# Graph attention and expert FFN on one core: slots two turns sooner, four experts' weights during the last sums, step owners on 128 partitions

### What does this kernel compute?

```python
# 6250 nodes of 256 values, 206250 edges sorted by dst (self loops included)
h = einsum('nf,fhd->nhd', layernorm(x), W)                       # 8 heads of 32
e = leaky_relu(a_src[src] + a_dst[dst], 0.2)                     # per edge and head
e_exp = exp(e - segment_max(e, dst)[dst])
x = x + relu(segment_sum(h[src] * alpha, dst) + bias)            # alpha: e_exp over its sum per dst
y = layernorm(x)
topk_vals, topk_idx = top_k(y @ gate_w + gate_b, 2)              # 2 of 16 experts
h = relu(y @ w1[e] + b1[e])                                      # 256 -> 512
moe = sum_k softmax(topk_vals)[k] * (h @ w2[e] + b2[e])          # 512 -> 256
x = x + layernorm(y + moe) * gamma + beta
```

### Which lines change?

The last turns of attend are peeled from the loop, and the turn two ahead of the last (near) computes the first part's slots in place of the last turn. ScalarE issues the loads of the weights of experts 0 to 3 in the last turn, to places of the arena that are free by then; places are rotated by five for that. The owner of each step is found with the step number on the partitions, summed over the experts, and turned to one row by two transposes on TensorE. SyncE loads the first two steps' rows before the owners are known, and b1 has a semaphore of its own.

```diff
+LOAD = 4
+TURN = 5
+WX = 2 * D * F // P
+assert TURN * WX >= W * TROW and (TURN + LOAD) * WX <= 2 * W * TROW
...
+def weights_at(arena):
+    both = arena[:, 0:X * WX].rearrange("p (x r) -> p x r", x=X)
+    return (both[:, :, 0:WX // 2].rearrange("p x (c f) -> p x c f", c=DC),
+            both[:, :, WX // 2:WX].rearrange("p x (c d) -> p x c d", c=FC))
...
-            with eng.Fori(1, half) as k:
-                k = k.with_bounds(min_val=1, max_val=MAXW // 2 - 3)
-                body(2 * k, 0, k, False)
-                body(2 * k + 1, 1, k, False)
-            body(2 * half, 0, half, True)
+            with eng.Fori(1, eng.snap(half - 1)) as k:
+                k = k.with_bounds(min_val=1, max_val=MAXW // 2 - 4)
+                body(2 * k, 0, k, False, False)
+                body(2 * k + 1, 1, k, False, False)
+            body(2 * half - 2, 0, half - 1, False, True)
+            body(2 * half - 1, 1, half - 1, False, False)
+            body(2 * half, 0, half, True, False)
...
-                if final:
+                if near:
                     nc.vector.sem_inc(part_steps, 1)
                     dve.wait_ge(part_lengths, 1)
                     find_slots(nc, Steps(dve, part_steps, 2), ps_part, 0.0, pick, rank, 0, PART, slot=slot, **part
                                ).then_inc(part_slots, 1)
+                if final:
                     add_sums(j, p, k)
...
+                if final:
+                    act.wait_ge(group_summed, NG * j)
+                    nc.scalar.sem_inc(act_went, 1)
+                    w1_sb, w2_sb = weights_at(arena)
+                    for e in range(LOAD):
+                        nc.scalar.dma_start(w1_sb[:, e + TURN, :, :], w1[e, :, :].rearrange("(c p) f -> p c f", p=P)).then_inc(weights_early, 16)
+                        nc.scalar.dma_start(w2_sb[:, e + TURN, :, :], w2[e, :, :].rearrange("(c p) d -> p c d", p=P)).then_inc(weights_early, 16)
                 if later:
                     gate_exp(j - 1)
                 if final:
                     spread(j, p)
                     gate(j)
                     gate_exp(j)
+                    act.wait_ge(weights_early, 32 * LOAD)
...
-                if final:
+                if near:
                     pe.wait_ge(part_steps, 2)
                     nc.tensor.matmul(ps_part, ones_b[:], chosen[:, 0, :], start=True, stop=True).then_inc(part_lengths, 1)
+                if final:
                     gate_turn(j, p)
...
-            sp.wait_ge(owners_ready, 1)
...
-            stepping(nc.sync, step, part_1, first_xy, lambda i, p, k: load_xy(i + AHEAD, (p + AHEAD) % RING))
+            for s in range(2):
+                step(s, s, lambda lag: s >= lag)
+            sp.wait_ge(owners_ready, 1)
+            stepping(nc.sync, step, part_1, first_xy, lambda i, p, k: load_xy(i + AHEAD, (p + AHEAD) % RING), begun=2)
...
-            dve.wait_ge(iota_made, 1)
-            for g in range(2):
-                steps.settle()
-                steps.do(nc.vector.tensor_tensor(through[:], iota_fb[:].unsqueeze(2).to_broadcast([1, CAP, X]),
-                                                 ends[0:1, g * X:(g + 1) * X].unsqueeze(1).to_broadcast([1, CAP, X]), ALU.is_ge))
-                steps.settle()
-                steps.do(nc.vector.tensor_reduce(owner_f[:, g, :], through[:], AX.X, ALU.add))
+            dve.wait_ge(places_made, 1)
+            for i in range(2):
+                steps.do(nc.vector.tensor_scalar(ended[:, i, :], ends[:], block_at[:, i:i + 1], 0.0, ALU.is_le, ALU.add,
+                                                 accum_out=owner_col[:, i:i + 1]))
             steps.settle()
-            steps.do(nc.vector.tensor_tensor(owner_f[:, 0, :], owner_f[:, 0, :], owner_f[:, 1, :], ALU.add))
-            steps.settle()
-            steps.do(nc.vector.tensor_scalar(owner_i[:], owner_f[:, 0, :], float(2 * X - 1), None, ALU.min))
+            nc.vector.sem_inc(owners_found, 1)
+            dve.wait_ge(owners_turned, 1)
+            steps.do(nc.vector.tensor_scalar(owner_i[:], ps_down[0][0:1, 0:2 * P], float(2 * X - 1), None, ALU.min))
...
-            for e in range(LOAD):
-                load_weights(e)
...
-            pe.wait_ge(small_loaded, 64)
+            pe.wait_ge(owners_found, 1)
+            for i in range(2):
+                done = nc.tensor.transpose(ps_down[0][0:1, i * P:(i + 1) * P], owner_col[:, i:i + 1], ident[:])
+            done.then_inc(owners_turned, 1)
+            pe.wait_ge(b1_loaded, 16)
```

More of the change, by code:

```diff
@@ L568, in attend @@
     queue_in, queue_out = g["queue_in"], g["queue_out"]
-    bias, gate_w, gate_b = (g[k] for k in ("bias", "gate_w", "gate_b"))
+    bias, gate_w, gate_b, w1, w2 = (g[k] for k in ("bias", "gate_w", "gate_b", "w1", "w2"))
     ident, upper, ones_b, iota_x, iota_n, one, eps, arena, bank, pair = (
@@ L582, in attend @@
     POST_STEPS = 9
-    GATE_STEPS = 15
+    GATE_STEPS = 16
     at = [0]
@@ L666, in attend @@
         zeros_made = sem("zeros_made")
+        weights_early = sem("weights_early")
         filled = sem("filled")
@@ L743, in windows @@
             half = pairs_of(eng)
-            body(0, 0, 0, False)
-            body(1, 1, 0, False)
-            with eng.Fori(1, half) as k:
-                k = k.with_bounds(min_val=1, max_val=MAXW // 2 - 3)
-                body(2 * k, 0, k, False)
-                body(2 * k + 1, 1, k, False)
-            body(2 * half, 0, half, True)
+            body(0, 0, 0, False, False)
+            body(1, 1, 0, False, False)
+            with eng.Fori(1, eng.snap(half - 1)) as k:
[5 more added lines that the diff above has]
+            body(2 * half, 0, half, True, False)
         block = ctx.enter_context(nc.Block())
@@ L776, in store_xy, with load @@
                 after(sp, xy_stored[1 - p], stored)
+                nc.sync.sem_inc(sp_went, 1)
                 b = block_of(sp, j)
                 sp.dma_start(xy[bass.ds(b * P, P), :], xy_out[:, p, :]).then_inc(xy_stored[p], 16)
-            def load(j, p, k, final):
+            def load(j, p, k, final, near):
                 if not final:
@@ L844, in _, with gather @@
             nc.gpsimd.sem_inc(pool_filled, 1)
-            def gather(j, p, k, final):
+            def gather(j, p, k, final, near):
                 slots = pool.value_load(plan[0:1, 1, bass.ds(j, 1)], min_val=LEAST_SLOTS + 1, max_val=W)
@@ L1055, in gate_rank @@
                 steps.settle()
-                assert steps.n == GATE_STEPS, steps.n
+                assert steps.n == GATE_STEPS - 1, steps.n
+                nc.vector.sem_inc(gate_steps, 1)
             a3 = acc[:, 0:D].rearrange("p (h d) -> p h d", h=H)
@@ L1097, in normalise, with attend_window @@
                                         ALU.add, ALU.mult).then_inc(y_ready, 1)
-            def attend_window(j, p, k, final):
+            def attend_window(j, p, k, final, near):
                 q, k_last, k_next = 1 - p, k - 1 + p, k + p
@@ L1407, in experts @@
     pick, share, rank, chosen, slot = (g[k] for k in ("pick", "share", "rank", "chosen", "slot"))
-    LOAD = 4
     STAGES = 2
@@ L1425, in sem @@
             return ctx.enter_context(nc.semaphore(name))
-        w1_sb = arena[:, 0:X * DC * F].rearrange("p (x c f) -> p x c f", x=X, c=DC)
-        w2_sb = arena[:, X * DC * F:X * (DC * F + FC * D)].rearrange("p (x c d) -> p x c d", x=X, c=FC)
+        w1_sb, w2_sb = weights_at(arena)
         b1_cols = sb("b1_cols", [P, X * FC])
@@ L1433, in experts @@
         beta_b = sb("beta_b", [P, D])
-        iota_fb = sb("iota_fb", [1, CAP])
+        block_at = sb("block_at", [P, 2])
+        ended = sb("ended", [P, 2, 2 * X])
+        owner_col = sb("owner_col", [P, 2])
         row_x = sb("row_x", [P, 2 * X])
@@ L1441, in experts @@
         picked = sb("picked", [P, NB, X])
-        owner_f = sb("owner_f", [1, 2, CAP])
-        owner_i = sb("owner_i", [1, CAP], I32)
-        owner = sb("owner", [1, CAP], I32)
+        owner_i = sb("owner_i", [1, 2 * P], I32)
+        owner = sb("owner", [1, 2 * P], I32)
         totals = sb("totals", [1, 3], I32)
@@ L1457, in experts @@
         final = arena[:, X * (DC * F + FC * D):][:, 0:RING * D].rearrange("p (r d) -> p r d", r=RING)
-        through = taken[0:1, :, :, :].rearrange("o r c d -> o (r c d)").bitcast(BF16)[:, 0:CAP * X].rearrange("o (j x) -> o j x", x=X)
         y_ring = final
@@ L1468, in experts @@
         small_loaded = sem("small_loaded")
-        weights_loaded = [sem(f"weights_loaded{i}") for i in range(X // LOAD)]
+        b1_loaded = sem("b1_loaded")
+        owners_found = sem("owners_found")
+        owners_turned = sem("owners_turned")
+        weights_loaded = {i: sem(f"weights_loaded{i}") for i in range(1, X // LOAD)}
         weights_ready = sem("weights_ready")
-        iota_made = sem("iota_made")
+        places_made = sem("places_made")
         lengths_ready = sem("lengths_ready")
@@ L1503, in experts, with stepping @@
         ps_down = [bank[4], bank[5]]
```

(27 more changed lines are left out.)

### What does the profiler show before the change?

One profiled execution on the slowest core, in us unless ns is written; L12 is line 12 of the kernel. 1 busy time (PEld: TensorE's weight loads), 2 busy tenths in 40 slices (PEclk: granted clock), 3 DMA queues, 4 the chain that ended last, 5 costly groups with the idle time before them and its releaser, 6 DMA issues. The chain is left out here.

```text
span 2906.7 us, 60657 instructions
## 1 busy us (share of the span) xinstructions
PE 1888.9 (65%) x16605; PEld 1551.4 (53%) x16606; DVE 1759.1 (61%) x4758; ACT 1404.1 (48%) x2753; POOL 1768.1 (61%) x1883
## 2 busy tenths in 40 slices
PE   5446666656666666665666665666567039999890
PEld 4335455545455555554554554555455038998780
DVE  5447767767676776776777676677677121113626
ACT  2425445545554554554555454455453016666762
POOL 0377777777777777777777777777772733003405
PEclk9667687778777777777877877877778569999995
DMA  4455656556566655656656565665662484225636
GB/s 163 159 153 178 194 185 200 169 184 202 167 202 189 187 182 189 203 171 189 202 176 191 183 188 181 190 196 169 189 203 69 147 305 157 70 69 155 203 96 182
DMA packets 227868, 507.96 MB, mean 175 GB/s; under 512 B 43004, under 2 KB 145258, under 8 KB 221278
## 3 DMA queue, kind: packets, MB, share of 16 engines
q0 software_dynamic: 89088, 250.06, 30.1%
q1 hardware_dynamic: 102384, 218.29, 21.5%
q10 hardware_dynamic: 36236, 38.13, 3.7%
HBM read 420.51 MB, written 87.46 MB: 175 GB/s over the span
## 5 line engine op out<-in xcount | busy, mean ns | idle before, releaser
L852 POOL DMA_INDIRECT arena<-table,idx x1639 | 1555.3, 949 | 539.1 <-issue 484.3
L1298 PE MATMUL bank<-arena 128*128 128x264 f32 x3528 | 1022.7, 446 | 59.5 <-issue 59.0
L1298 PEld LDWEIGHTS bank<-arena 128*128 128x128 f32 x3528 | 752.3, 223 | 210.6 <-issue 62.1
L1006 DVE TENSOR_TENSOR arena<-arena,bank 128x1024 f32<-128x1024 f32 x441 | 513.7, 1209 | 9.0 <-DVE end_lo L954 4.7
L1202 ACT ACTIVATE apart<-arena 128x512 f32<-128x512 int32 x441 | 307.0, 717 | 48.7 <-DMA arena<-dst_pad 18.0
L1620 POOL DMA_INDIRECT taken<-queue_out,slot x98 | 99.9, 1019 | 360.1 <-DVEq L1731 213.0
L1210 ACT ACTIVATE arena<-apart,one 128x512 bf16<-128x512 f32 x441 | 302.5, 706 | 0.0
L1191 ACT CAST arena<-to_node_b 128x512 f32<-128x512 bf16 x441 | 240.5, 615 | 120.4 <-PE bank L1298 109.7
L1267 PE MATMUL bank<-ident,a_src 128*96 128x128 f32 x147 | 52.7, 358 | 372.6 <-DVE a_src L933 372.6
L922 DVE TENSOR_TENSOR to_node_b<-arena,bank 128x1536 bf16<-128x1536 f32 x150 | 262.0, 1749 | 12.3 <-DVE end_lo L954 9.9
L1688 DVE TENSOR_TENSOR rows_out<-bank,b_b 128x256 f32<-128x256 f32 x114 | 48.4, 424 | 351.9 <-DMA queue_out<-rows_out 326.3
(11 more groups left out here) (271 smaller groups left out, 2564.3 us busy)
## 6 DMA issues: line engine op xcount, KB each, us to landing
arena<-dst_pad SPq DMA_DIRECT2D x49, 2304.0 KB
arena<-table,idx POOLq DMA_INDIRECT x1639
queue_in<-zeros SPq DMA_DIRECT2D x49, 384.0 KB, 3.7
arena<-in_L_ffn_w_dram ACTq DMA_DIRECT2D x32, 512.0 KB, 11.2
rows_in<-queue_in SPq DMA_DIRECT2D x114, 128.0 KB
queue_out<-rows_out ACTq DMA_DIRECT2D x114, 128.0 KB
queue_out<-zeros SPq DMA_DIRECT2D x49, 256.0 KB, 4.5
xy<-xy_out SPq DMA_DIRECT2D x49, 256.0 KB
```

What stands on the lines that cost most here:

```text
L852: nc.gpsimd.indirect_dma_start(rows[p][:, s, :], None, table[:, :], bass.IndirectOffsetOnAxis(ap=idx[:, p, s:s + 1], axis=0)).then_inc(row ...
L1006: nc.vector.tensor_tensor(r, r, prob[:, s, :].unsqueeze(3).to_broadcast([P, GS, H, HD]), ALU.mult).then_inc(weighted, 1)
L1298: done = nc.tensor.matmul(ps_sum, to_node[:, s, :], rows[p][:, s, :], start=(s == 0), stop=(s == W - 1))
```

### What were the times without the change?

| what | before |
| --- | --- |
| time, median of 3 runs | 2906.76 us (2904.91 to 2913.85) |
| profiled execution: its own time, its span | 2908.53 us, 2906.7 us |
| TensorE busy, its granted clock over the span | 1888.9 us (65%), 0.783 |
| VectorE, ScalarE, GpSimd busy | 1759.1, 1404.1, 1768.1 us |
| DMA moved | 507.96 MB, 175 GB/s |

### What was predicted before the run?

The prediction took the scatter, waiting for the slots, as the path to the experts' part, and full DMA engines as the bound in its head: 2907 - 35 - 11 = 2861 us, 2846 to 2877 in 8 of 10 cases.

### Did it help?

New time over old: 0.9835, so faster.

The changed kernel takes 2859.1 us (median of 4 runs, 2858.53 to 2861.59) against 2906.68 us: a ratio of 0.9835, with a 95% interval of 0.9823 to 0.9848, or 47.6 us less. The profiled execution took 2858.53 us, with a span of 2856.7 us; 50.0 us less than the span before.

A forecast was written before the change was run, and what follows sets the result against it.

The forecast's parts named there:

- That the scatter is the path: Between last sums and expert loop: GpSimd idled 56.72 us for the slots, then scattered 58 row groups until 2330.5; experts opened 2341.3.
- The first scatter near 2215, 42 us sooner, held by the y load and 5 us of slot work ahead of it: Before the experts: slots found two turns sooner, GpSimd then held by gathers and SyncE's first y load; first scatter 42 us sooner.
- 7 us lost to the early weights beside the scatter: During the scatter: 4 MB of early weights share the DMA engines, two scatters about 4 us instead of 2.55; 7 us back.
- 35 were forecast: Before the experts' part: net gain of 35 us, from a first scatter 42 us sooner less 7 us for the early weights.
- 11 us in the head, since only 4 MB fewer go through full DMA engines: Experts' part, 2341 to 2411: DMA engines full at 370 GB/s, so 4 MB less is worth 11 us, not 15 to 20.
- a wait that simply goes: Start of the experts' part: the wait for the owners, which came 12.9 us in, at 2354.2, was forecast to go.
- After 2411 nothing changes: Experts' part after 2411: TensorE runs back to back, and nothing there changes.
- The other side: Last gates and scatter: ScalarE's eight weight issues, up to 4.7 us each, eat all the gain; about 2910 us; no separate chance given.
- near 2273 as forecast: Before the experts' part: VectorE's last gate work was to end near 2273, ahead of the scatter's end near 2296.

### Why was the prediction right, and which step missed?

The main cause of the 47.6 us is the earlier finding of the first part's slots. GpSimd had been waiting 56.72 us for them, and behind that wait stood 58 scatters in a row, on which the experts' part opens. With the early weights and the owners both put back and only the slots still sooner (in the new form of the loop and with the weights' new places) the kernel took 2866.2 us against 2906.9, 40.7 us less; with the slots alone put back it took 2894.6, 35.5 us more than the change, and the experts opened at 2339.3 us instead of 2297.3. The rest comes from a head of the experts' part shortened from 69.3 to 58.5 us.

**That the scatter is the path** (it was said that TensorE had nothing to do from 2268 to 2341 because the scatter ran late): right. The first scatter moved from 2256.8 to 2209.4, and the opening followed it from 2341.3 to 2297.3. In all eight kernels measured GpSimd's next part opens 11.8 us behind the last scatter's start. The four with early slots opened the experts at 2298.5 us on average, the four with late slots at 2339.2, or 40.7 us apart.

**The first scatter near 2215, 42 us sooner, held by the y load and 5 us of slot work ahead of it:** right in the holder and in the 5 us. The wait did end with the y load, which was issued at 2206.4 (2207.8 before). VectorE's timeline shows the slot work paid in full in its turn, between the last copy of gathered rows and the add of the turn's sums (start, duration, and in brackets the idle time ahead). First the kernel before:

```profile
2172.50 0.21 DVE L933 COPY a_src<-arena 128x96 f32<-128x96 f32 x1 [8.22 <-DMA arena<-table,idx]
...
2187.10 0.43 DVE L1071 TENSOR_TENSOR acc<-acc,bank 128x264 f32<-128x264 f32 x1 [1.49 <-issue]
```

and the changed kernel:

```profile
2165.01 0.20 DVE L948 COPY a_src<-arena 128x96 f32<-128x96 f32 x1
...
2183.66 0.19 DVE L1424 CAST slot<-part_slot_f 128x58 int32<-128x58 f32 x1
2185.14 0.43 DVE L1087 TENSOR_TENSOR acc<-acc,bank 128x264 f32<-128x264 f32 x1 [1.29 <-issue]
```

That is 20.1 us instead of 14.6. The load was not later all the same, because this turn stood 7.5 us sooner in the profile of the change, with no wait for rows in it. Where the turn stands moves by some us from profile to profile, and why is open: in the other three kernels with late slots this copy came at 2168.5 to 2169.1, in the other three with early slots at 2168.0 to 2172.2. The first scatter came between 2209.4 and 2215.7 in the four kernels with early slots, and between 2253.0 and 2256.8 in the four with late ones. The means lie 42.5 us apart, which is the forecast; the 47.4 us between the profiles before and after are an early case against a late one.

**7 us lost to the early weights beside the scatter:** over-sized. First to last scatter took 76.1 us with the early weights and 72.8 with them put back, so 3.3 us; with the early weights and the old owners it took 76.9 us, so 4.1 us. The price had been read in the head of the experts' part, where a pair of scatters took about 4 us instead of 2.55. But GpSimd issues a load of its own between the pairs there, 0.58 us and 0.30 us idle, so that much of the difference was not the weights; and the DMA engines were full there for all of the 70 us. The early weights fill them for about 20 us (2237 to 2257, share 0.96 against 0.50 with those loads put back), and leave the rest of the scatter alone. Together these two terms make 44.0 us (47.4 less 3.3) where 35 were forecast.

**11 us in the head, since only 4 MB fewer go through full DMA engines:** right in size, 10.8 us. And right in cause: the head moved 25.8 MB before and 21.4 MB with the change, both at a mean near 370 GB/s. But this is only half of it: with 4 MB less and the old owners the head took 64.9 us, as the DMA engines stood half idle (share 0.49) for 14.5 us while the other loads waited for the owners. With fast owners and the 4 MB back, the owners came 4.0 us after the opening and the head still took 68.7 us. The prediction treated the owners as a wait that simply goes; in fact they decide how much the removed traffic is worth: 4.4 us of head without the fast owners, 10.8 us with them. In the medians: loads put back alone 2869.4 us; owners put back alone 2869.3; both put back 2866.2; neither 2859.1. Against that stand the 5.0 us that the places for the early loads cost later on (below).

The Trainium skill, DMA: Bandwidth & Descriptors, gives under Specifications a limit of about 358 GB/s for a core at device memory and 435 GB/s for the fabric. The full stretches here ran at 370 to 389 GB/s (before: 370 from 2341 to 2411), above the first and under the second. The Trainium skill, in the same page's section Bandwidth, says that the lower figure is for two streaming cores that share the memory, and here one core ran.

**"After 2411 nothing changes":** this step missed. The rest of the kernel took 500.9 us instead of 496.1. The new places of the expert weights, which the early loads need, cost most or all of this: applied to the kernel before alone they made it 5.0 us slower (ratio 1.002, 1.0007 to 1.0033), with 501.0 us behind the head, while the peeled turns alone cost nothing that shows (0.9991, 0.9977 to 1.0005), with 495.6 us. What the new places bring into every step was overlooked: an add and a mask of the expert's number, on ScalarE and on TensorE. In two steps of the loop it lengthens ScalarE's idle time ahead of its copy by 0.17 us per step, where TensorE sets the pace and hides it. That the time is lost by it where joins run beside the steps and each step waits for an earlier store is likely but not shown, and the addresses themselves were not tried apart from it.

So 44.0 + 10.8 - 4.8 = 50.0 us between the two profiles, and 47.6 between the medians; forecast were 46. The near agreement owes something to luck: two errors of 9 and 5 us in opposite directions, the 9 being about 4 us of too high a price for the early weights and 5 us of where the turns happened to stand in the two profiles.

**The other side** (ScalarE's weight issues holding up the last gates, and a stalled scatter, to about 2910 us) did not come: the eight issues took 7.7 us, the longest 3.30, and the scatter waited 3.2 us more in all for its loads. The gate's exponential ran right behind the eight issues at 2244.90, 1.4 us after its input was there (2243.47), and VectorE had other work for most of that. Its last gate work ended at 2262.2 us, 5.9 us sooner than before and not near 2273 as forecast, mostly since 4.8 us of slot work were gone from the last turn. The changed kernel's timeline of ScalarE:

```profile
2240.59 3.30 ACTq L1259 DMA_DIRECT2D arena<-in_L_ffn_w_dram  x1
2243.92 0.94 ACTq L1260 DMA_DIRECT2D arena<-in_L_ffn_w_dram  x1
2244.90 0.20 ACT L1200 ACTIVATE ratio<-gap 128x1 f32<-128x1 f32 x1 [7.41 <-PE bank L1323]
```

### What carries over to other kernels?

Where a long string of work of one engine waits for a small result, see how early that result's inputs are complete, and then which wait comes next; that one bounds the gain (here the y load, 12 us behind the last gather). In a stretch where the DMA engines are full, moving traffic out of it and shortening the chain that starts the rest of the traffic can be worth far more together than apart (here 10.8 us of head together, 4.4 and 0.6 us alone, and nothing alone in the medians). And follow a place that is moved at one end to every step that reads it: here that cost 5.0 us in a kernel where nothing had been counted for it.

### What was not expected of the hardware?

With an add and a mask of a register ahead of ScalarE's copy, the engine's idle time before it was 0.11 us longer in one step and 0.22 us longer in the next (0.75 against 0.64, and 1.39 against 1.17 us; the kernel with only the new places of the weights against the kernel before), which is as much as some of its small operations (0.20 us).

Four MB of loads beside 58 indirect scatters of 128 rows each lengthened these by only 3.3 us in 73, though the DMA engines were full for 20 us: three of the scatters waited for a y load, 1.72, 1.78 and 0.61 us, and the others kept the pace of 1.28 us.
